# Sixteen gathered experts: routes and gather two experts ahead, output weighting on another engine

## The diff under test

`take_routes` and the gather of expert e+2 are done in expert e, with those of expert 1 ahead of the loop. `expert_out` goes from VectorE to ScalarE, and each half is announced by itself. `hid` holds two chunks, so that `h_hi` and `h_lo` are made in pairs. Down weights are loaded, half by half, between the pieces of gate and up weights, and are split earlier. The turning goes from chunk 6 to chunk 4. `eo` lies in the space of `x1`.

```diff
-        hid = [sb(f"hid{i}", [P, C], F32, side="right") for i in range(2)]
+        hid = [sb(f"hid{i}", [P, 2, C], F32, side="right") for i in range(2)]
-        eo = [sb(f"eo{i}", [P, 2, D], F32, side="right") for i in range(2)]
+        eo = [x1[:, 2 * i:2 * i + 2, :] for i in range(2)]
...
                         sp.wait_ge(s_wlo, PIECES * (e + 1) + j + 1)
                         load(e + 2, j)
-                load_down(e + 1)
+                    if j in (0, 2):
+                        load_down(e + 1, j // 2)
...
                 pool.wait_ge(s_xst, 16 * B)
+                if e >= 2:
+                    pool.wait_ge(s_xgt, e - 1)
...
-                pool.wait_ge(s_eo, e + 1)
...
                 for ch in range(2):
+                    pool.wait_ge(s_eo, 2 * e + ch + 1)
...
             gather(0)
+            gather(1)
             for e in range(E):
                 if e >= 2:
                     scatter(e - 2)
-                if e + 1 < E:
-                    gather(e + 1)
+                if e + 2 < E:
+                    gather(e + 2)
...
+            def hidden_high(e, k, m):
+
+                act.wait_ge(s_hid, IC * e + 2 * m + 2)
+                act.activation(h_hi[k][:, 2 * m:2 * m + 2, :], hid[m % 2][:, :, :], ACT.Copy).then_inc(s_hhi, 1)
+
+            def expert_out(e):
+
+                act.wait_ge(s_dn, e + 1)
+                act.wait_ge(s_idx, e + 1)
+                if e == 0:
+                    act.wait_ge(s_out, 16 * B)
+                if e >= 2:
+                    act.wait_ge(s_scat, 32 * (e - 1))
+                for ch in range(2):
+                    act.activation(eo[e % 2][:, ch, :], ps_dn[e % 2][:, D * ch:D * ch + D], ACT.Copy,
+                                   scale=wt[:, e, 1, ch:ch + 1]).then_inc(s_eo, 1)
...
+                    if i == 0 and e >= 2:
+                        expert_out(e - 2)
+                    if i in (2, 4, 6):
+                        hidden_high(e, k, i // 2 - 1)
+                    if i in (1, 5):
+                        down_high(e, k, i // 4)
+                    if e + 1 < E:
+                        if i % 2 == 0:
+                            high_part(e + 1, 1 - k, i // 2)
+                        if i == 5:
+                            copy_gathered(e + 1, 1 - k)
+                hidden_high(e, k, IC // 2 - 1)
+            for e in range(E - 2, E):
+                expert_out(e)
...
             gathered_low(0)
+            take_routes(1)
             for e in range(E):
                 more = e + 1 < E
                 for i in range(IC):
-                    if i == 2 and more:
-                        take_routes(e + 1)
                     hidden(e, i)
-                    if i:
-                        hidden_low(e, i - 1)
-                    if i == 0 and e >= 2:
-                        expert_out(e - 2)
-                    if i == 4:
-                        down_low(e, 0)
+                    if i in (3, 5, 7):
+                        hidden_low(e, i // 2 - 1)
+                    if i in (2, 6):
+                        down_low(e, i // 4)
                     if i % 2 and more:
                         low_part(dve, e + 1, (e + 1) % 2, i // 2)
-                    if i == 2 and e + 2 < E:
-                        one_hot(e + 2)
-                    if i == IC - 2 and more:
+                    if e + 2 < E:
+                        if i == 2:
+                            one_hot(e + 2)
+                        if i == 6:
+                            take_routes(e + 2)
+                    if i == 5 and more:
                         gathered_low(e + 1)
-                hidden_low(e, IC - 1)
-                down_low(e, 1)
-            for e in range(E - 2, E):
-                expert_out(e)
+                hidden_low(e, IC // 2 - 1)
...
-                    if i == 1 and not (last and k == 1):
-                        routes(e + 1, 1 - k)
-                    if i == IC - 2 and not (last and k == 1):
+                    if i == 5 and not last:
+                        routes(e + 2, k)
+                    if i == 4 and not (last and k == 1):
                         turn_gathered(e + 1, 1 - k, p + k)
 
             routes(0, 0)
             while filled[0] < len(slots):
                 fill_slot()
+            routes(1, 1)
```

More of the change, by code:

```diff
@@ L518, in load, with load_down @@
                 sp.dma_start(raw[j][:, :].rearrange("p (c i) -> p c i", c=DC), src).then_inc(s_raw[j], 16)
[L520 to L526, removed]
+            def load_down(e, j):
+                src = WdT[e].rearrange("(c p) d -> p c d", p=P)[:, IC // 2 * j:IC // 2 * j + IC // 2, :]
+                if e:
+                    sp.wait_ge(s_dlo, 2 * (e - 1) + j + 1)
+                sp.dma_start(wd[j][:, :].rearrange("p (c d) -> p c d", d=D), src).then_inc(s_wd[j], 16)
             sp.wait_ge(s_us, 4 * B)
@@ L530, in _ @@
                 load(0, j)
-            load_down(0)
+            for j in range(2):
+                load_down(0, j)
             for b in range(B):
@@ L811, in down_high @@
                 act.wait_ge(s_wd[j], 16 * (e + 1))
-                if not isinstance(e, int) or e >= 2:
+                if e >= 2:
                     act.wait_ge(s_dn, e - 1)
                 act.activation(d_hi[k][j][:, :], wd[j][:, :], ACT.Copy).then_inc(s_dhi, 1)
[L816 to L828, removed]
-                    if i:
[L830 to L838, removed]
+            def hidden_high(e, k, m):
[6 more added lines that the diff above has]
+                    act.wait_ge(s_out, 16 * B)
+                if e >= 2:
+                    act.wait_ge(s_scat, 32 * (e - 1))
+                for ch in range(2):
+                    act.activation(eo[e % 2][:, ch, :], ps_dn[e % 2][:, D * ch:D * ch + D], ACT.Copy,
+                                   scale=wt[:, e, 1, ch:ch + 1]).then_inc(s_eo, 1)
             while taken[0] < len(slots):
@@ L842, in _ @@
             copy_gathered(0, 0)
-            experts(act, body)
+            for e in range(E):
+                k = e % 2
+                for i in range(IC):
+                    act.wait_ge(s_gu, IC * e + i + 1)
+                    if IC * e + i >= 2:
+                        act.wait_ge(s_hid, IC * e + i - 1)
+                    act.activation(gl[i % 2][:, :], ps_g_of(k, i)[:, 0:C], ACT.Gelu).then_inc(s_gl, 1)
+                    if i == 0 and e >= 2:
[12 more added lines that the diff above has]
+                expert_out(e)
         @block.vector
@@ L1087, in gathered_low, with hidden_low @@
                                   x_hi[e % 2][:, :, :].bitcast(F32), ALU.subtract).then_inc(s_xlo, 1)
[L1089 to L1097, removed]
             def hidden(e, i):
                 dve.wait_ge(s_gl, IC * e + i + 1)
-                n = IC * e + i
-                if n >= 2:
+                n = IC // 2 * e + i // 2
+                if n >= 2 and i % 2 == 0:
                     dve.wait_ge(s_h, n - 1)
[L1105 to L1110, removed]
+                dve.tensor_tensor(hid[i // 2 % 2][:, i % 2, :], ps_g_of(e % 2, i)[:, C:2 * C], gl[i % 2][:, :], ALU.mult).then_inc(s_hid, 1)
+            def hidden_low(e, m):
+                dve.wait_ge(s_hhi, IC // 2 * e + m + 1)
+                dve.tensor_tensor(h_lo[e % 2][:, 2 * m:2 * m + 2, :], hid[m % 2][:, :, :],
+                                  h_hi[e % 2][:, 2 * m:2 * m + 2, :].bitcast(F32), ALU.subtract).then_inc(s_h, 1)
             def down_low(e, j):
@@ L1344, in down @@
                 if i == 0 and (not isinstance(e, int) or e >= 2):
-                    pe.wait_ge(s_eo, e - 1)
+                    pe.wait_ge(s_eo, 2 * (e - 1))
                 if i % (IC // 2) == 0:
                     pe.wait_ge(s_dlo, 2 * e + 1 + i // (IC // 2))
-                pe.wait_ge(s_h, IC * e + i + 1)
+                if i % 2 == 0:
+                    pe.wait_ge(s_h, IC // 2 * e + i // 2 + 1)
                 j, at = i // (IC // 2), D * (i % (IC // 2))
```

## The computation

```python
scores = jax.nn.softmax(logits, axis=-1).T
topk_weight, topk_idx = jax.lax.top_k(scores, C)
xg = flat_x[topk_idx]
g = jnp.einsum('ecd,eid->eci', xg, Wg)
u = jnp.einsum('ecd,eid->eci', xg, Wu)
h = jax.nn.gelu(g, approximate=False) * u
eo = jnp.einsum('eci,edi->ecd', h, Wd)
eo = eo * topk_weight[..., None]
flat_out = jnp.zeros_like(flat_x).at[topk_idx.reshape(-1)].add(eo.reshape(-1, d))
```

## Where the time went without the edit

| | |
|---|---|
| median of 3 runs | 824.35 us (821.86 to 824.9) |
| the profiled execution's own time | 820.17 us |
| its span in the trace | 818.4 us |
| mean granted TensorE clock | 0.965 |
| busy share of the span: PE / DVE / ACT / POOL | 89% / 76% / 60% / 38% |

### Its profile

How to read it: one execution, slowest core, us unless ns; L and a number is a source line. 1 busy time by engine, 2 the same in 40 slices (tenths; PEclk the granted TensorE clock), 3 DMA queues, 4 the chain that set the end, 5 groups by cost and what they waited for, 6 DMA issues and landing times. The chain is left out here.

```text
span 818.4 us, 15540 instructions
## 1 busy us (share of the span) xinstructions
PE 731.6 (89%) x5368; PEld 587.1 (72%) x5368; DVE 621.8 (76%) x1507; ACT 487.6 (60%) x866; POOL 307.7 (38%) x274
## 2 busy tenths in 40 slices
PE   7789999999999999987798868999999998998992
PEld 5465565556566656646687757999999998988892
DVE  4478897789787888854778737989888887988751
ACT  1188888778887898863343116666666655665540
POOL 5627616261436300004333141244444443444413
PEclk9889999999999999998799989999999999999996
DMA  6783535242433210004300026667666666766512
GB/s 212 177 247 88 141 120 135 75 123 81 121 103 108 55 40 2 27 8 141 109 27 26 0 66 211 204 200 204 190 183 182 186 189 174 198 193 188 148 40 26
DMA packets 78718, 101.22 MB, mean 124 GB/s; under 512 B 5696, under 2 KB 55616, under 8 KB 78656
## 3 DMA queue, kind: packets, MB, share of 16 engines
q1 hardware_dynamic: 72512, 92.05, 37.5%
q0 software_dynamic: 6144, 8.39, 5.8%
HBM read 82.59 MB, written 17.83 MB: 123 GB/s over the span
## 5 line engine op out<-in xcount | busy, mean ns | idle before, releaser
L712 ACT ACTIVATE sp<-sp,mn 128x512 f32<-128x512 f32 x256 | 180.2, 720 | 71.9 <-DVE mn L862 70.5
L862 DVE CUSTOM_DVE_ANT_0 sp<-ps_s,am 128x512 f32<-128x512 f32 x256 | 171.6, 685 | 61.3 <-PE ps_s L1160 60.5
L1170 PE MATMUL ps_t<-ident,sp 128*128 128x128 f32 x1024 | 158.1, 277 | 7.5 <-DVE pt L870 3.8
L1170 PEld LDWEIGHTS ps_t<-ident,sp 128*128 128x128 f32 x1024 | 126.5, 143 | 52.9 <-issue 26.0
L694 POOL DMA_INDIRECT out<-eo,idx x32 | 85.8, 2683 | 162.7 <-DVE eo L1096 154.8
L1235 PE MATMUL ps_t<-x_hi,w_hi 128*128 128x256 f32 x384 | 109.5, 285 | 3.4 <-DVE x_lo L1086 3.4
L1236 PE MATMUL ps_t<-x_lo,w_hi 128*128 128x256 f32 x384 | 108.0, 281 | 0.0
L1237 PE MATMUL ps_t<-x_hi,w_lo 128*128 128x256 f32 x384 | 107.7, 281 | 0.0
L1160 PE MATMUL ps_s<-ks,qs 96*128 96x512 bf16 x256 | 100.6, 395 | 3.9 <-DMA ks<-k_parts 3.9
L719 ACT ACTIVATE pt<-ps_t 128x512 f32<-128x512 f32 x160 | 93.4, 584 | 9.3 <-PE ps_u L1179 8.8
L828 ACT ACTIVATE gl<-ps_t 128x256 f32<-128x256 f32 x96 | 36.8, 383 | 85.4 <-PE ps_t L1237 85.4
(11 more groups left out here) (214 smaller groups left out, 1577.6 us busy)
## 6 DMA issues: line engine op xcount, KB each, us to landing
raw<-in_WgT SPq DMA_DIRECT2D x32, 512.0 KB, 4.6
raw<-in_WuT SPq DMA_DIRECT2D x32, 512.0 KB, 4.7
wd<-in_WdT SPq DMA_DIRECT2D x32, 512.0 KB, 5.3
q_stacks<-parts SPq DMA_DIRECT2D x48, 128.0 KB
qs<-q_stacks SPq DMA_DIRECT2D x16, 384.0 KB, 4.4
am<-in_adj SPq DMA_DIRECT2D x4, 1024.0 KB, 7.6
mk<-in_mask SPq DMA_DIRECT2D x16, 256.0 KB, 6.6
k_parts<-parts SPq DMA_DIRECT2D x24, 128.0 KB
```

Source lines behind the costliest of these rows:

```text
L712: act.activation(sp[u % SP_RING][:, :], sp[u % SP_RING][:, :], ACT.Exp, bias=mn[:, u % SP_RING:u % SP_RING + 1], scale=-1.0).then_inc(s_ex ...
L862: dve.tensor_tensor_reduce(sp[u % SP_RING][:, :], ps_s[u % 3][:, :], am[b % 2][:, qt, :], 1.0, LARGEST, ALU.add, ALU.min, mn[:, u % SP_RIN ...
L1170: i = pe.transpose(ps_t[s % 3][:, P * qt:P * qt + P], sp[(4 * h + qt) % SP_RING][:, P * kt:P * kt + P], ident[:, :])
```

## Expected

The prediction took TensorE's matmul stream to bound the experts, its idle time nearly all waits for the gather. Its sum was 824.35 - 18.4 + 0.6 - 1 = 805.5 us, range 799 to 813.

## Measured

The edit saved 3.4% of the run time.

The changed kernel takes 795.68 us (median of 4 runs, 795.21 to 797.14) beside 824.62 us (821.86 to 825.09) for the kernel before on the same chip: 28.9 us less, ratio 0.9659 with a 95% interval of 0.9634 to 0.9684. Forecast were 805.5 us and a range that began at 799. The profiled execution took 795.88 us, its span is 794.1 us.

What follows compares the result with a forecast made beforehand.

Steps and rivals of the forecast that it cites:

- the stage is bound by TensorE, and that the gather's wait is its only large gap: Sixteen experts, about the last 330 us: TensorE sets the pace, idle at most about 1.3 us in 20, nearly all awaiting gathers.
- The term of 18.4 us: Experts: TensorE's transposes of gathered tokens wait for the gather's DMA 13 times, 18.4 us in all, which should go.
- The rest hardly counts: Remaining parts, such as VectorE losing 0.87 us of output weighting per expert, were given no term of their own.
- the gather would go more than one whole expert ahead of its use, with over ten microseconds of slack: Experts: routes and gather move over one whole expert ahead of use, leaving the gather over ten microseconds of slack.
- The rival, a lower clock under the gapless stream: 280 us of steady work: TensorE granted say 0.87 clock, adding 42 us, ending near 848 us; chance of slower 0.03.
- The reason given for the late gather: GpSimd: routes ready at 648.0 us, but a scatter's two halves are issued first, so the gather starts only at 653.05.
- the relief of VectorE "is what lets it keep up": Experts: VectorE, busy 17 to 19 us in 20, must follow a shorter expert of about 18 us; losing work allows this.
- The term of 1 us for the tail: Kernel's end: the last two output weightings no longer stand behind a down-weight subtraction, giving about 1 us back.
- The term of 0.6 us for the routes ahead of the loop: Before the expert loop: taking the routes of expert 1 there adds about 0.6 us.

## Afterwards

### Why the prediction was wrong in size and right in direction

**The main cause.** The kernel became faster because TensorE no longer waits, once per expert, for the gathered rows. In the kernel before, GpSimd issued the gather of the next expert 5 us after its routes were ready, behind the two issues of a scatter. Exchanging these two calls of GpSimd, and nothing else, took the time from 823.98 to 801.30 us: 22.7 of the 28.9 us. Another 2.3 us come at the very end, where the output weighting of expert 14 no longer stands behind a down-weight subtraction: this move alone shortened the stretch from the last gelu to the end from 22.3 to 20.0 us. Of the remaining 4 us, 1.4 lie in the thirteen steady experts, 2 to 14 (233.0 us after, 234.4 with the calls exchanged); no run shows what part of the change gives them. The rest is within the spread of the runs and of the baseline (medians of the kernel before were 823.98, 824.62 and 826.01 us), and was not told apart.

**That the stage is bound by TensorE, and that the gather's wait is its only large gap,** was right. After the change TensorE is busy 20.00 us in every 20 us window from 520 to 780 us, and one wait of 1.2 us for the gather is left out of 13.

**The term of 18.4 us is the step that failed.** It was the idle time recorded for these waits in one profile, and it was subtracted from the median of the timed runs. The exchange of the two GpSimd calls measured 22.7 us for it. Three things lay between, of which the first is an inference from two profiles. First, that profile was of an execution of 820.17 us, faster than every timed run of this kernel (821.25 us and more). It had 13 waits of 18.4 us in all; a second profiled execution, of 826.07 us, had 14 waits of 21.4 us. So the median probably belongs with waits between these two, not with those of the fastest execution. Second, recorded idle time is less than the time lost. In the first profile the waits within experts 2 to 14 add up to 16.4 us (the 13th, 1.97 us, lies in the first expert, where the exchange still leaves one of 1.0 us), and those experts took 19.8 us more than with the calls exchanged. The same is seen in one expert: experts that waited took about 19.7 us in the second profile and 18.05 us with the calls exchanged, 1.65 us more, with waits of 1.2 to 1.65 us and mostly near 1.5; the matmul before a gap shows 0.28 us busy though the next one could have started 0.12 us after it. Third, the clock: behind waits of 2.28, 2.14 and 1.94 us the granted clock fell for a few microseconds (0.61, 0.60 and 0.74 in windows of 4 us), and those experts took 21.7 to 21.9 us, some 2.2 more than their neighbours. The Trainium skill describes this pattern in "TensorE: Matmul & The Clock Gate", section "HAM oscillation — how this bites in real kernels": waits for DMA after which the clock drops and the next matmuls start cold. The traces agree for these three waits. But the clock stayed at 1.00 behind a wait of 1.84 us in the same profile as the first of them, and in the first expert behind 1.97 us there and behind 2.38 us in a kernel with the two calls exchanged, so the length of the wait alone does not decide it. That the wait is the cause of the fall is not shown by a test of its own; no kernel without the waits showed a clock below 1.00 in any 20 us window between 520 and 780 us.

**How the miss adds up.** The forecast was 18.9 us of gain, the measured one 28.9. Of these 10 us the gather's term accounts for 4.3, the tail for at least 1.3 and the routes ahead of the loop for 0.6 (both below). The last 4 lie in what was put at nothing with "The rest hardly counts": 1.4 are seen in the steady experts, the others stay open.

**That the gather would go more than one whole expert ahead of its use, with over ten microseconds of slack,** was wrong. In the changed kernel a gather issued at 650.62 us is used at 661.04, 10.4 us later in experts of 18 us, and with 3.3 and 4.6 us to land 4 to 6 us are slack. With only the two calls exchanged the gather was issued 8.5 us before its use, and that was already enough.

**The rival, a lower clock under the gapless stream,** did not come about: the granted clock is 1.00 from 500 to 780 us after the change. In the kernel before it was 0.92 from 680 to 700 us, behind one of the gather waits.

**The reason given for the late gather,** the scatter in front of it, was right but not whole. (The sentence that the transposes want the rows "some 2 us later than" they can land has it the wrong way round: they could have started at 656.88 us and started at 658.32, 1.44 us later, when the rows had landed.) Moving only the weighting to ScalarE, with the gather still behind the scatter, gave 800.75 us against 826.01; the changed kernel with only its early routes, gather and turning taken back took 802.69 us. Neither is a full cure: experts 2 to 14 took 236.7 and 236.9 us in these two, 234.4 with the calls exchanged. The scatter was late and long itself: its weighting stood behind other work in VectorE's queue, and each issue took 3.0 to 3.5 us.

**That the relief of VectorE "is what lets it keep up"** was wrong. With the gather two experts ahead and all of VectorE's old work the time was 799.81 us, with VectorE busy 18.4 us in the 20 from 540 us on and TensorE busy in all of them. What the weighting's move gives is the earlier scatter, a second cure for the same wait, and a part of the end.

**The term of 1 us for the tail** was too small: 2.3 to 2.5 us. The prediction counted the delay of the weighting, about what one subtraction takes (1.22 us). In the kernel before the weighting of expert 14 began 3.5 us after the last gelu, and 1.1 us after it where only it was moved ahead (on top of the exchanged calls): it had stood also behind the low part of the last hidden chunk, for which VectorE waited 0.80 us for ScalarE. All of this counts at the end because the last scatter starts only when the one before it has completed, so that the start of the first moves the whole chain. With the weighting moved to ScalarE and nothing else, the stretch from the last gelu to the end was 21.2 us, so that alone gives about 1 us; a down-weight split of ScalarE (1.05 us) still stood ahead of the weighting there.

**The term of 0.6 us for the routes ahead of the loop** cannot be seen: the first gelu starts 0.7 us later than in the first profile of before and 1.3 us later than in the second, but expert 2 begins 0.6 to 1.1 us earlier. The first gelu of the experts lay between 490.0 and 492.9 us over all kernels, a spread larger than the term.

### What to carry to other kernels

When an engine in order issues both a transfer that someone waits for and one that nobody waits for, put the first one first; here two exchanged calls were worth 22.7 us of 824. Price a wait by the length of the repeated period with and without it, not by its recorded idle time, and subtract it from the time of the execution that recorded it: a profile can be one of the fastest executions. Before adding up the parts of a change, ask whether two of them cure the same wait: here each half alone took the time to 800 to 803 us, and together they gave only 4 to 7 us more.

### What the runs showed of the hardware

- The issue of one half of an indirect scatter takes 1.56 us where VectorE is idle (at the end of the kernel before) and 3.02 and 3.48 us beside VectorE's subtractions and its one-hot comparison. The first half of the gather takes 1.02 us, but 3.08 us where it starts beside that comparison (2.28 us, both operands in SBUF). The Trainium skill says in "SBUF — State Buffer", section "Who interferes with whom", that a VectorE instruction with two SBUF inputs contends with a GpSimd instruction that reads SBUF. These durations agree in direction. But the gather's issue of 1.02 us in the kernel before (653.05 us) ran beside a subtraction of VectorE too, so not every such overlap lengthens an issue; no run here separates which operand is the one that matters.
- The clock can fall inside a wait of about 2 us: behind the wait that ended at 700.67 us the first transposes already took 1.06 instead of 0.66 us, and the granted clock was 0.60 in that window of 4 us. Behind a wait of 2.38 us in the first expert of another kernel it stayed at 1.00. The wait need not be for a DMA: in the second profile of the kernel before the matmuls behind a wait of 1.99 us for VectorE, at 506.23 us, took 0.41 instead of 0.28 us, and the clock was 0.78 from 504 to 508 us.
